# Two images in the mixer's first contraction, two columns in its last, and two intermediate arrays stored in another order

## The edit

`u_dram` becomes (image, a, channel, c), and `store_u` writes each tile in two transfers, one for each image, with runs of 64 floats. A load of the first transform then takes two images as 98 partitions in runs of 4096 floats. `D1`, `D4`, `Ei` and `inm` hold the matrices twice, and `D4` has two blocks on the diagonal of a 98 x 128 matrix, so one matmul transforms two images at once: eight matmuls of 512 columns for each pair, 128 rows out. `S1` has the image on its partitions; `s1_dram` becomes (image, real or imaginary, residue, c, channel) and the store is 128 runs of 4096 floats. `Sin` is loaded in four transfers rather than two, as c by image by channel with runs of 64 floats. `y1_dram` becomes (pair, real or imaginary, residue, c, two images' channels), stored in runs of 128 floats. The last transform loads `Y1` in two transfers of 64 partitions with runs of 4096 floats, one for c below 32 and one for the rest, and multiplies c and c + 32 in one matmul: 128 rows, 128 stationary and 98 moving columns, with `E2` in two blocks on the diagonal. Four such matmuls share a bank, and DVE's addition covers the same number of elements.

```diff
             def store_u(d, i):
                 hold(sp, "sp", u_ready, d * NWIN + i + 1)
-                sp.dma_start(u_dram[at(d * (2 * C), 2 * C), i * ROW:i * ROW + ROW], U[:, :]).then_inc(u_stored, 16)
+                for m in range(2):
+                    sp.dma_start(u_dram[at(d * 2 + m), i * NWIN:i * NWIN + NWIN].rearrange("n a c b -> (n c) a b"),
+                                 U[C * m:C * m + C, :].rearrange("c (a b) -> c a b", a=NWIN)).then_inc(u_stored, 16)
...
-    s1_dram = nc.dram_tensor("s1_dram", (2, AL, NB, COLS), F32).ap()
+    s1_dram = nc.dram_tensor("s1_dram", (n_img, 2, AL, NB, C), F32).ap()
...
-    y1_dram = nc.dram_tensor("y1_dram", (2, AL, NB, COLS), F32).ap()
+    y1_dram = nc.dram_tensor("y1_dram", (n_img // 2, 2, AL, NB, 2 * C), F32).ap()
...
-                sp.dma_start(D1[:, :], dft).then_inc(ws_loaded, 16)
-                sp.dma_start(Ei[:, :], idft).then_inc(ws_loaded, 16)
-                sp.dma_start(inm[:, :, :], inmask).then_inc(ws_loaded, 16)
-                sp.dma_start(outm[:].rearrange("r i x -> r (i x)"), outmask.partition_broadcast(RA)).then_inc(ws_loaded, 16)
+                sp.dma_start(outm[:].rearrange("r i x -> r (i x)"), outmask.partition_broadcast(2 * RA)).then_inc(ws_loaded, 16)
+                sp.wait_ge(cleared, 1)
+                for j in range(2):
+                    sp.dma_start(D1[NA * j:NA * j + NA, RA * j:RA * j + RA], dft).then_inc(ws_loaded, 16)
+                    sp.dma_start(Ei[RA * j:RA * j + RA, :], idft).then_inc(ws_loaded, 16)
+                    sp.dma_start(inm[NA * j:NA * j + NA], inmask).then_inc(ws_loaded, 16)
...
-                def load(j, n):
+                def load(k, p):
 
-                    hold(sp, "sp", s1_mm, n * 8 + 8)
-                    src = u_dram[bass.ds(n * C, C), :].rearrange("d (a c) -> a d c", c=NB)
-                    for rows in in_two(NA):
-                        sp.dma_start(U[j][rows], src[rows]).then_inc(u_in[j], 16)
+                    hold(sp, "sp", s1_mm, p * 8 + 8)
+                    src = u_dram[bass.ds(p * 2, 2)].rearrange("j a c b -> (j a) (c b)")
+                    for rows in in_two(2 * NA):
+                        sp.dma_start(U[k][rows].rearrange("a c b -> a (c b)"), src[rows]).then_inc(u_in[k], 16)
...
+                nc.gpsimd.memset(D1[:], 0.0).then_inc(cleared, 1)
                 nc.gpsimd.memset(Mbd[:], 0.0).then_inc(cleared, 1)
                 nc.gpsimd.memset(fil, 0.0).then_inc(cleared, 1)
+                nc.gpsimd.memset(E2[:], 0.0).then_inc(cleared, 1)
...
                 for q in range(2):
                     for n in range(4):
-                        evacuate(n // 2, n % 2, q)
+                        if n % 2 == 0:
+                            evacuate(n // 2, q)
                         choose(q, n)
...
-                            mm(ps[0:RA, m, :], D4[:, cls, :], U[j][:, d0:d0 + nd, c0:c0 + w],
+                            mm(ps[:, m, :], D4[:, cls, :], U[k][:, d0:d0 + nd, c0:c0 + w],
                                start=True, stop=True).then_inc(s1_mm, 1)
...
-                        sp.dma_start(Sin[half], s1_dram[r].rearrange("a c x -> c a x")[:, bass.ds(p * 2, 2), :])\
-                            .then_inc(in_loaded, 16)
+                        for k in range(2):
+                            sp.dma_start(Sin[half, k, :].rearrange("c (b d) -> c b d", d=C),
+                                         s1_dram[:, r, bass.ds(p * 2 + k, 1)].rearrange("b a c d -> (a c) b d"))\
+                                .then_inc(in_loaded, 16)
...
-                            sp.dma_start(y1_dram[r].rearrange("a c x -> c a x")[:, bass.ds(p * 2 + k, 1), :]
-                                         .rearrange("c a x -> c (a x)"), Ys[k][half, :]).then_inc(y_stored[k], 16)
+                            sp.dma_start(y1_dram[:, r, bass.ds(p * 2 + k, 1)].rearrange("q a c x -> (a c) q x"),
+                                         Ys[k][half, :].rearrange("c (q x) -> c q x", x=2 * C)).then_inc(y_stored[k], 16)
...
-                    src = y1_dram.rearrange("r a c x -> (r a) c x")[:, :, bass.ds(p * 2 * C, 2 * C)]
-                    sp.dma_start(Y1[k][:].rearrange("r c b e -> r c (b e)"), src).then_inc(y_in[k], 16)
+                    src = y1_dram[bass.ds(p, 1)].rearrange("q r a c x -> (q r a) (c x)")
+                    for h in range(2):
+                        sp.dma_start(Y1[k][RA * h:RA * h + RA].rearrange("r c x -> r (c x)"),
+                                     src[:, h * NB * C:(h + 1) * NB * C]).then_inc(y_in[k], 16)
...
-                                last = nc.tensor.matmul(ps[:, m, NA * n:NA * n + NA],
-                                                        Y1[k][:, c].rearrange("r b e -> r (b e)"),
-                                                        E4[:, class_of(c), :], start=True, stop=True)
+                                last = nc.tensor.matmul(ps[:, m, 2 * NA * n:2 * NA * n + 2 * NA], Y1[k][:, c, :],
+                                                        E2[:, class_of(c), :], start=True, stop=True)
```

More of the change, by code:

```diff
@@ L1388, in mixer @@
             pht = tensor(ctx, "pht", [NA, NB, KPHI])
[L1389 to L1394, removed]
+            U = [tensor(ctx, f"U{k}", [2 * NA, C, NB]) for k in range(2)]
+            S1 = [tensor(ctx, f"S1{k}", [2 * RA, NB, C]) for k in range(2)]
+            fil = S1[0][0:NA].rearrange("a c d -> a (c d)")[:, 0:KAP * NB].rearrange("a (k c) -> a k c", k=KAP)
+            Sp = S1[1][0:RA].rearrange("r c d -> r (c d)")[:, 0:NB * KAP].rearrange("r (c k) -> r c k", k=KAP)
             ws_loaded = sem("ws_loaded")
@@ L1500, in _ @@
                     for k in range(2):
-                        for j in range(2):
-                            evacuate(k, j, q)
+                        evacuate(k, q)
             @block.vector
@@ L1558, in _ @@
                     nc.vector.tensor_scalar(D4[:, cls, :], D1[:, :], inms[:, cls:cls + 1], None, ALU.mult)
-                    last = nc.vector.tensor_tensor(E4[:, cls, :], Ei[:, :], outs[:, cls * NA:cls * NA + NA], ALU.mult)
+                for cls in range(3):
+                    for h, mask in enumerate((cls, 3)):
+                        rows = slice(RA * h, RA * h + RA)
+                        last = nc.vector.tensor_tensor(E2[rows, cls, NA * h:NA * h + NA], Ei[rows, :],
+                                                       outs[rows, mask * NA:mask * NA + NA], ALU.mult)
                 last.then_inc(mats_ready, 1)
@@ L1605, in _ @@
                 pe.wait_ge(mats_ready, 1)
-                with pe.Fori(0, n_img // 2) as q:
-                    for j in range(2):
-                        n = q * 2 + j
-                        hold(pe, "pe", u_in[j], q * 32 + 32)
+                with pe.Fori(0, n_img // 4) as q:
+                    for k in range(2):
+                        p = q * 2 + k
+                        hold(pe, "pe", u_in[k], q * 32 + 32)
                         for m, (cls, d0, nd) in enumerate(CUTS):
                             c0, w = CLASSES[cls]
-                            hold(pe, "pe", s1_dve if m % 2 else s1_act, n * 4 + (m // 2 + 1))
-                            mm(ps[0:RA, m, :], D4[:, cls, :], U[j][:, d0:d0 + nd, c0:c0 + w],
+                            hold(pe, "pe", s1_dve if m % 2 else s1_act, p * 4 + (m // 2 + 1))
+                            mm(ps[:, m, :], D4[:, cls, :], U[k][:, d0:d0 + nd, c0:c0 + w],
                                start=True, stop=True).then_inc(s1_mm, 1)
@@ L1860, in mixer @@
             PAIR_IMGS = n_img // 2
-            GC = 8
-            GROUPS = NB // GC
-            Y1 = [tensor(ctx, f"Y1{k}", [RA, NB, 2, C]) for k in range(2)]
+            GC = 4
+            GROUPS = NB // 2 // GC
+            Y1 = [tensor(ctx, f"Y1{k}", [2 * RA, NB // 2, 2 * C]) for k in range(2)]
             Xr = [tensor(ctx, f"Xr{k}", [2 * C, TOKENS]) for k in range(2)]
@@ L2014 @@
     x2_dram = nc.dram_tensor("x2_dram", (rows, TOKENS), F32).ap()
-    u_dram = nc.dram_tensor("u_dram", (rows, TOKENS), F32).ap()
+    u_dram = nc.dram_tensor("u_dram", (x.shape[0], NA, C, NB), F32).ap()
     attention(nc, x, qkv_w, qkv_b, lepe_w, wo_w, wo_b, mats, x2_dram, u_dram)
```

72 lines of the change are left out of this document (35 added, 37 removed).

## The program it belongs to

```python
x = x + conv_block(ln_c(x))            # windowed attention (top 4 of 49 windows), depthwise 3x3, projection
t = to_tokens(x)                       # 16 x 3136 tokens x 64 channels
t = t + ffn(ln_t(t))                   # mixer over tokens
x = from_tokens(t)

# ffn: four branches, of which gumbel-argmax picks one; branch i sees the first T // (1, 2, 4, 8) tokens
Vf = rfft(phi, n=4096); Up = rfft(u, n=4096); Um = rfft(u * sgn, n=4096)
U_plus  = irfft(Vf * Up)[:sl];  U_minus = irfft(Vf * Um)[:sl] * sgn
out = einsum(U_plus, sigma**0.25, M_plus[i]) + einsum(U_minus, sigma**0.25, M_minus[i])
out += sum_k shift(u, k) @ M_u[i][k]   # k = 0, 1, 2
```

## Where the time went without the edit

| what | value |
|---|---|
| runs | 4976.98, 4986.31, 4998.5 us (median 4986.31) |
| the profiled execution | 4985.82 us, span 4984.0 us, mean granted clock 0.853 |
| PE busy | 3849.6 us (77%) |
| DVE, ACT, POOL busy | 2427.0, 2301.1, 1261.4 us |
| transfers | 778340 packets, 484.86 MB, mean 97 GB/s |

### Profiler output for the unedited kernel

One profiled execution on the slowest core, in us unless ns is written; L12 is line 12 of the kernel. 1 busy time (PEld: TensorE's weight loads), 2 busy tenths in 40 slices (PEclk: granted clock), 3 DMA queues, 4 the chain that ended last, 5 costly groups with the idle time before them and its releaser, 6 DMA issues. The chain is left out here.

```text
span 4984.0 us, 164012 instructions
## 1 busy us (share of the span) xinstructions
PE 3849.6 (77%) x52926; PEld 2748.4 (55%) x52926; DVE 2427.0 (49%) x4011; ACT 2301.1 (46%) x5133; POOL 1261.4 (25%) x4158
## 2 busy tenths in 40 slices
PE   4247788687778778777877777788949799999889
PEld 1124565455555545555544554556612388888789
DVE  2254575475556556545655654665625233333311
ACT  1125565555555555555555555567813233333300
POOL 1022343243334324333433433344400000000000
PEclk9998888888888888887888888889955699999955
DMA  2324434343433434343344334333259543444486
GB/s 77 106 61 100 97 91 104 97 97 91 102 93 89 102 97 95 89 104 91 87 103 100 91 91 104 95 83 67 41 76 141 90 106 84 107 103 88 103 184 166
DMA packets 778340, 484.86 MB, mean 97 GB/s; under 512 B 483369, under 2 KB 752042, under 8 KB 773130
## 3 DMA queue, kind: packets, MB, share of 16 engines
q1 hardware_dynamic: 718210, 407.83, 37.1%
q10 hardware_dynamic: 59360, 67.44, 4.7%
HBM read 264.35 MB, written 209.19 MB: 95 GB/s over the span
## 5 line engine op out<-in xcount | busy, mean ns | idle before, releaser
L554 POOL COPY Ksel<-Kexp 96x128 int32 x3136 | 925.3, 337 | 1793.2 <-PE ps L1182 1640.0
L917 DVE TENSOR_REDUCE Mx<-ps 128x2 f32<-128x512 f32 x1568 | 1060.1, 687 | 497.3 <-PE ps L1160 490.0
L766 ACT ACTIVATE Pr<-ps 128x1024 f32<-128x1024 f32 x784 | 800.9, 1022 | 973.9 <-PE ps L1182 824.4
L1180 PE MATMUL ps<-Qbd,Ksel 96*128 96x128 bf16 x6272 | 901.5, 233 | 24.9 <-issue 23.9
L1182 PE MATMUL ps<-MT,each 84*128 84x128 bf16 x6272 | 901.8, 233 | 0.0
L687 ACT ACTIVATE Vsel<-Vpx 64x72 f32 x3136 | 815.4, 260 | 136.4 <-DMA Vpx<-v_dram 66.2
L1160 PE MATMUL ps<-Ksel,Qbd 96*128 96x256 bf16 x3136 | 644.2, 289 | 139.1 <-POOL Ksel L554 94.3
L1180 PEld LDWEIGHTS ps<-Qbd,Ksel 96*128 96x128 bf16 x6272 | 661.4, 106 | 110.6 <-issue 101.2
L1182 PEld LDWEIGHTS ps<-MT,each 84*128 84x128 bf16 x6272 | 662.4, 106 | 102.8 <-issue 95.0
L1199 PE MATMUL ps<-Pr,Vsel 128*9 128x64 f32 x25088 | 530.9, 228 | 118.9 <-ACT Vsel L687 66.7
L1199 PEld LDWEIGHTS ps<-Pr,Vsel 128*9 128x9 f32 x25088 | 386.9, 94 | 310.3 <-issue 309.6
(11 more groups left out here) (166 smaller groups left out, 3604.3 us busy)
## 6 DMA issues: line engine op xcount, KB each, us to landing
q_dram<-Pq SPq DMA_DIRECT2D x336, 112.0 KB
k_dram<-Pk SPq DMA_DIRECT2D x336, 112.0 KB
Kexp<-k_dram ACTq DMA_DIRECT2D x112, 336.0 KB, 4.4
Qbd<-q_dram SPq DMA_DIRECT2D x224, 168.0 KB, 4.2
Vpx<-v_dram ACTq DMA_DIRECT2D x112, 252.0 KB
s_dram<-S SPq DMA_DIRECT2D x8, 2048.0 KB, 12.7
Sin<-s_dram SPq DMA_DIRECT2D x32, 512.0 KB, 5.7
z_dram<-Zs SPq DMA_DIRECT2D x128, 128.0 KB, 4.0
```

The lines of the kernel that those rows point to most:

```text
L554: nc.gpsimd.tensor_copy(dst[:, w, :, k, :], src[:, :, bass.ds(win[k] * (PX // 2), PX // 2)])\
L766: nc.scalar.activation(Pr[k][:].rearrange("q c p h x -> q (c p h x)"), ps[:, ST0 + 2 * k:ST0 + 2 * k + 2, :].rearrange("q a b -> q (a b)") ...
L917: nc.vector.tensor_reduce(Mx[u % 2][:, 2 * half:2 * half + 2, w], ps[:, half, :].rearrange("q (p k) -> q p k", p=2), AX.X, ALU.max).then_i ...
L1180: mm(out, Ksel[u % 2][:, w, p, 2 * c:2 * c + 2, :].rearrange("r k x -> r (k x)"), query(u, w, p), start=True, stop=False)
```

## Forecast, written ahead of the run

PE was taken to bound both transforms and the stage by frequency, there with a load wait each step. Attention, start-up, first transform, frequency, last transform: 6 + 2 - 124 + 46 - 95 = -165; 4985.8 - 165 = 4821 us, range 4750 to 4900.

## On the chip

Run time went down by 3.4%.

The changed kernel takes 4812.39 us (median of four runs, 4809.75 to 4828.14) where the kernel before takes 4985.68: a ratio of 0.9657, 95% interval 0.9627 to 0.9687. The forecast was 4821. Times are medians; in the last experiment two runs of the kernel before, 6747 and 10050 us at other granted clocks, are left out. The profiled execution has a span of 4809.4 us.

What follows compares the result with a forecast made beforehand.

Steps and rivals of the forecast that it cites:

- First transform: First transform and drain: halved records take 234.2 us to 110.6, -124 (-114 to -133); loop 100, between 91 and 109.
- Stage by frequency: Stage by frequency: shorter runs of Sin lengthen the wait for Fw and lower the clock, +46 us (10 to 100).
- The load: Stage by frequency: Sin in 256-byte runs at 158 GB/s takes 2.0 us more, 16 times, 32 us (10 to 67).
- The clock: Stage by frequency: ten more steps drop to clock 0.50 after the wait, 1.4 us each, 14 us (0 to 22).
- Last transform: Last transform: transfers become the bound at 17.0 us a pair, Y at 227 GB/s; 240.2 us becomes 145, -95.
- Start-up: Start-up ahead of the first transform: more small loads and 1.6 MB before the first matmul, +2 us (-3 to +8).
- Attention: Attention: each of 56 stores of U becomes two with shorter runs, +6 us, bounds 0 and 67.
- The rule on distances in HBM: Sin's load: rows a large power of two apart load slower; 8.6 us instead of 6.6, kernel 32 us longer, 4853.
- (1): Strided loads slower than their neighbours: Sin at 100 GB/s, stage by frequency +116, kernel 4891 us; chance 0.18.
- (2): Slower than before: Sin under 64 GB/s at the wait for Fw, 5059 us at 50 GB/s; chance 0.06 including no change.
- (3): Long runs do better: Y at 401 GB/s, Sin at 200, first transform -133, kernel 4749 us; chance 0.10.
- (4): Both transforms: 98 and 128 rows leave the clock at 0.50, kernel 4831 us; chance 0.66 together with the main case.

Runs made afterwards that it cites:

- e1_sin_4k: Changed kernel with the four loads of Sin reading 4 KB runs again (numbers in wrong order): stage by frequency 798.3 us, kernel 4778.78 us.
- e6_u_old: Changed kernel with tokens stored in the old layout and U loaded in 256-byte runs: first to last matmul of the first transform 103.5 us, kernel 4837.56.
- e7_y_old: Changed kernel with y1_dram in the old layout, Y loaded in 512-byte runs: last transform 162.8 us, stage by frequency 845.0, kernel 4829.39.
- e12_att_store: The last experiment: kernel before with only the change's two split stores of U: 4997.7 us against 4985.7, ratio 1.0022.
- e2_sin_near: Changed kernel with Sin's 256-byte runs 16 KB apart in HBM rather than 1 MiB (numbers in wrong order): stage by frequency 850.3 us.
- e9_y128: Changed kernel with y1_dram rearranged so Y1 loads in one transfer of 128 partitions: last transform 114.4 us, kernel 4779.4.
- e4_double: Changed kernel with two buffers each for Sin, Sf and Fw, loops over pairs of steps: stage by frequency 884.8 us, kernel 4861.27.

## Review

### Why the prediction came out right, and where its terms were off

The time lies 9 us below the forecast and well inside the range; the sign, the order of the terms and what bounds each stage held. That it is as near as 9 us is partly luck: the five terms are off by 4 to 14 us each with both signs, and the attention of the profiled execution is 14 us shorter than the mean of the same code.

- **First transform, -137.5 for -124.** The halved records and the transfers as the next bound were right. Mis-sized was the loop, 86.9 us for 100, even below my 91. I let four pairs go by DVE's 13.0 us and four by the transfers' 9.7. But the first two pairs are loaded during the start-up, and PE needs only the copies of the pair before, so they passed in 16.1 us; then PE mostly waits for `U` and starts a pair every 11.4. That pace is the transfers', and longer than my 9.7, because I gave the load of `U` the 349 GB/s of a store. The last two windows below lie in a store of `S1` and in a load of `U`: 399 and 253 GB/s, by which 2.1 and 1.6 MB take 5.2 and 6.3 us, an estimate. So the two errors partly cancelled. The clock did rise: at 98 rows it is at 1.00 within a pair. The drain was right (9.8 for 10.6).

```profile
3712.62 16.11 PE L1620 MATMUL mps<-U,D 98*128 98x512 f32 x32 [45.30 <-DMA U<-u_dram]
...
3732.18 9.70 PE L1620 MATMUL mps<-U,D 98*128 98x512 f32 x16 [3.45 <-DMA U<-u_dram]
...
3743.72 8.80 PE L1620 MATMUL mps<-U,D 98*128 98x512 f32 x16 [1.83 <-DMA U<-u_dram]
...
3744.00:3747.00 3.00, 3.00 (x5) 1.23 (x4) 2.97 (x4) 0.00 (x0) 0.00 (x0) 0.54 1.04 399
3748.50:3752.00 3.50, 3.50 (x10) 1.51 (x8) 3.46 (x2) 2.96 (x4) 0.00 (x0) 1.00 0.94 253
```

- **Stage by frequency, +50.3 for +46.** The place and the cause were right (e1_sin_4k), the two terms wrong in opposite ways. The load: +1.3 us a step, 20 us in all, for 2.0 and 32; 1.05 MB in 4.6 + 1.3 us is some 177 GB/s (two windows in a load show 176 and 181), nearer to `Zr`'s 200 than the midpoint I took between that and `U`'s 119, which e6_u_old showed to be no bound. The wait of 2.75 us a step is less than the 3 to 4 that I named as the sign. The clock: PE's busy time grew by 758.9 - 729.1 = 29.8 us, for 14. Not ten but 13 more steps lost it, and each lost 2.3 us, not 1.4: I counted only the stretch that the earlier trace rows show at 0.50, and the four small multiplies ahead of it and the climb behind it run slow too. That `y1`'s short stores and the two issues cost next to nothing was right (e1_sin_4k; 5 us at most by e7_y_old).
- **Last transform, -89.8 for -95.** The bound was right, 17.3 us a pair for 17.0. Mis-sized was `Y`'s rate, 209 GB/s for 227: 10.0 us rather than 9.2. Of that 0.3 us a pair reach the pace, 2 us in all; the other 3 lie at the stage's two ends.
- **Start-up, +7.1 for +2.** I subtracted a gain in rate, but `U` stands behind 4480 KB of weights that move at much the same pace as before (113 and 108 GB/s over 30 us), and twice its bytes come after them: PE waits 45.30 us for `U` ahead of its first matmul (the rows above), where it waited 38.3.
- **Attention, +6:** +11 (4 to 17), by e12_att_store. The price of an issue was taken from the old pattern.
- **The rule on distances in HBM** that I weighed would have cost 32 us, and no such cost came: the stage is 850.3 us with the runs 16 KB apart (e2_sin_near) and 850.0 with 1 MiB. The rule as the Trainium skill has it, "DMA: Bandwidth & Descriptors", section "Latency and other measured facts", is for rows of 16 KiB, and the distance in it is that from one partition to the next. Here the distance lies between the runs of one partition, so I applied it where it doesn't speak, and no run here tests it.
- **Rivals.** Strided loads at 100 GB/s (1) or under 64 (2) didn't come: 177. `Y` didn't reach 401 (3), but would have with one wide transfer (e9_y128). The clock didn't stay at 0.50 (4). The first transform gave even more than the -133 of (3).

### What to carry to other kernels

Short runs of a load cost only as much time as something waits for the load. Where the transfers bound the stage, that is all of it (17 us for `U`, 13 for `Y` here). Where they don't, before giving up a layout, put what is needed first ahead in the queue under a semaphore of its own (here some 73 us for a few lines). Price a longer wait of PE twice, as the wait and as the slow clock behind it; here the second was the larger. Load all 128 partitions in one transfer where you can; for the load of `U`, 253 GB/s into 96, this is untried. Look at the instruction queue before trusting a loop that was unrolled.

### What the runs showed of the hardware that I had not expected

- PE busy without a gap stayed at a granted clock of 0.50 for 218.7 us with matmuls of 49 rows, and the same in the last transform with 64; with 98 and 128 rows the same stages reach 1.00 (the last one from 4677 to 4682 us, for instance). The change also doubles the matmuls' columns, on the stationary side in the first and on the moving side in the last, so these runs don't show that the rows alone do it.
- Idle times of 1.1 to 2.0 us at a step's start left the clock up in 13 of 15 steps, in two kernels (the kernel before, e1_sin_4k); in the changed kernel, with 2.75 us in the mean, it was down in 15 of 15.
- One transfer into 128 partitions moved 431 GB/s where two into 64 each moved 209 and one into 96 moved 253, and issuing these two from different engines changed nothing (150.4 us for 150.1).
- A loop body of two steps was fetched in every round (78 code transfers for 9) and cost PE some 77 us of idle time in 26 stops (e4_double).
- Runs of 256 bytes moved as fast 1 MiB apart as 16 KB apart (stage 850.0 and 850.3 us).
